# Second stage by token tile: unit order, the last fold of context values, and the tail

### What is the reference?

```python
x = _layernorm(x + _L0_attn_ref(x, ...))
x = _layernorm(x + _L0_xattn_ref(x, ctx_2048, mask, ...))      # the second stage
x = _layernorm(x + _L0_ffn_ref(x, ...))
...
def _L0_xattn_ref(hidden_states, encoder_hidden_states, attention_mask, Wq, bq, Wk, bk, Wv, bv, Wo, qn_w, kn_w):
    q = (hidden_states @ Wq + bq).reshape(b, s, 16, 128).transpose(0, 2, 1, 3)
    k = (encoder_hidden_states @ Wk + bk).reshape(b, se, 4, 128).transpose(0, 2, 1, 3)
    v = (encoder_hidden_states @ Wv + bv).reshape(b, se, 4, 128).transpose(0, 2, 1, 3)
    k, v = jnp.repeat(k, 4, axis=1), jnp.repeat(v, 4, axis=1)
    q, k = _rmsnorm(q, qn_w), _rmsnorm(k, kn_w)
    scores = jnp.einsum('bhsd,bhed->bhse', q, k) * scale + attention_mask[:, None, :, :]
    probs = jax.nn.softmax(scores, axis=-1)
    out = jnp.einsum('bhse,bhed->bhsd', probs, v)
    return out.transpose(0, 2, 1, 3).reshape(b, s, 16 * 128) @ Wo
```

### What does the change do?

Unit i becomes tile i // 4 and quad i % 4: all four quads of tile 0 first, then those of tile 1. The fold of quad 3's values moves from ahead of the first projection to behind the scores of unit 1. The turn of the second tile of the previous norm moves behind `project(0)`. From unit 6 on, TensorE, ScalarE and VectorE have a written-out order; the last scores go to a query bank; the norm sums and applies tile 0, then tile 1, where it summed both first. `project_part` of the later fold (L1371) is placed at other points of that tail. GpSimd's list is unchanged: root of unit 0, split of quad 3, root of unit 1, and so on.

```diff
@@ -646,6 +646,7 @@
     kbank, vbank, VALUES = kvbank[0:KEYS, :], kvbank[KEYS:P, :], slice(KEYS, P)
     vwbank = b[2:4]
     UNITS = QUADS * TILES
+    score = lambda i: qbank[0] if i == UNITS - 1 else scorebank
     k, v, ksq = (a.cut(KV * HD) for _ in range(3))
     kss, kms, krms = (a.cut(KV) for _ in range(3))
 
@@ -684,7 +685,7 @@
 
     splits, xs = st.splits, st.xs
     for g, s in enumerate((WV_SLOT, QK_SLOTS[0], QK_SLOTS[1], WO_SLOTS[0])):
-        splits.add("ca_wq", g, d["ca_wq"][g], s, q_projected, TILES * (g + 1))
+        splits.add("ca_wq", g, d["ca_wq"][g], s, q_projected, QUADS + g + 1)
     ring.add("ca_wk", 0, d["ca_wk"], kv_projected, 1)
     ring.add("ca_wv", 0, d["ca_wv"], kv_projected, 1)
     for g in range(QUADS):
@@ -765,14 +766,14 @@
 
     def tensor(pe):
         def project(i):
-            g, t = divmod(i, TILES)
+            t, g = divmod(i, QUADS)
             if t == 0:
                 pe.wait_ge(*splits.arrival("ca_wq", g))
             w = splits.parts("ca_wq", g, DC, BANK)
             if i >= 2:
                 pe.wait_ge(q_ready, i - 1)
             for c, k, m, first, end in passes():
-                last = pe.matmul(qbank[t][:, :], xs[:, k, c, tile_cols(t)], w[:, m, c, :], start=first, stop=end)
+                last = pe.matmul(qbank[i % 2][:, :], xs[:, k, c, tile_cols(t)], w[:, m, c, :], start=first, stop=end)
             last.then_inc(q_projected, 1)
 
         def turn_q(i):
@@ -785,12 +786,12 @@
 
         def scores(i):
             pe.wait_ge(qT_ready, i + 1)
-            if i:
+            if i == 0:
+                pe.wait_ge(kT_ready, 1)
+            elif i < UNITS - 1:
                 pe.wait_ge(scaled, i)
-            else:
-                pe.wait_ge(kT_ready, 1)
             for j in range(QUAD):
-                last = pe.matmul(scorebank[:, tile_cols(j)], qT[i % 2][:, j, :], kT[:, i // TILES, :],
+                last = pe.matmul(score(i)[:, tile_cols(j)], qT[i % 2][:, j, :], kT[:, i % QUADS, :],
                                  start=True, stop=True)
             last.then_inc(scored, 1)
 
@@ -816,30 +817,40 @@
             fold_values(pe, g)
         before.tensor_turn(pe, 0)
         turn_keys(pe, k, slice(0, KEYS), kturn, k_normed, k_turned)
+        pe.wait_ge(k_biased, 1)
+        pe.wait_ge(st.xs_lo, 2)
+        project(0)
         before.tensor_turn(pe, 1)
-        fold_values(pe, 3)
-        pe.wait_ge(k_biased, 1)
-        for i in range(TILES):
-            pe.wait_ge(st.xs_lo, i + 2)
-            project(i)
-        pe.wait_ge(vw_ready, QUADS)
-        for i in range(UNITS + 2):
-            if i < UNITS:
-                turn_q(i)
-            if i + 2 < UNITS:
-                project(i + 2)
-            if i < UNITS:
-                scores(i)
+        project(1)
+        pe.wait_ge(vw_ready, 3)
+        pe.wait_ge(st.xs_lo, 3)
+        for i in range(UNITS - 2):
+            turn_q(i)
+            project(i + 2)
+            scores(i)
+            if i == 1:
+                fold_values(pe, 3)
             if i == 2:
                 pe.wait_ge(before.summed, before.end)
-            if 2 <= i < UNITS:
+            if i == 4:
+                pe.wait_ge(vw_ready, QUADS)
+            if i >= 2:
                 project_out(i - 2)
-            if i >= UNITS - 1 and i - UNITS + 1 < DC:
-                st.fold.tensor_project_part(pe, 0, i - UNITS + 1)
-            if 1 <= i <= UNITS:
+            if i:
                 turn_probs(i - 1)
-            if i >= UNITS:
-                project_out(i - 2)
+        turn_q(UNITS - 2)
+        project_out(UNITS - 4)
+        scores(UNITS - 2)
+        turn_q(UNITS - 1)
+        st.fold.tensor_project_part(pe, 0, 0)
+        scores(UNITS - 1)
+        turn_probs(UNITS - 3)
+        project_out(UNITS - 3)
+        turn_probs(UNITS - 2)
+        st.fold.tensor_project_part(pe, 0, 1)
+        turn_probs(UNITS - 1)
+        project_out(UNITS - 2)
+        project_out(UNITS - 1)
 
     def scalar(act):
         def squares(i):
@@ -870,8 +881,10 @@
 
         def keep_probsT(i):
             act.wait_ge(turned, i + 1)
-            if i >= 2:
-                act.wait_ge(out_done, i - 1)
+            if i == QUADS + 1:
+                act.wait_ge(n.out_ready, n.base + 1)
+            elif i >= 2:
+                act.wait_ge(out_done, i - 1 if i <= QUADS else i - 2)
             act.activation(probsT[i % 2][:, :, :], pairbank[:, 0:2 * P].rearrange("p (h n) -> p h n", h=2),
                            ACT.Copy).then_inc(probsT_ready, 1)
 
@@ -897,24 +910,31 @@
         act.wait_ge(k_turned, 1)
         act.activation(kT[:, :, 0:KEYS], kturn[:, 0:KV * KEYS].rearrange("p (g k) -> p g k", g=KV), ACT.Copy,
                        scale=gain).then_inc(kT_ready, 1)
-        keep_folded(3)
         squares(0)
-        for i in range(UNITS + 2):
-            if i < UNITS:
-                keep_qT(i)
-            if i == UNITS:
-                exps(i - 1)
+        for i in range(UNITS - 2):
+            keep_qT(i)
             if i >= 2:
                 keep_probsT(i - 2)
-            if 1 <= i < UNITS:
+            if i:
                 exps(i - 1)
             if i + 1 < UNITS - 2:
                 squares(i + 1)
+            if i == 1:
+                keep_folded(3)
+        keep_probsT(UNITS - 4)
+        keep_qT(UNITS - 2)
+        exps(UNITS - 3)
+        keep_qT(UNITS - 1)
+        exps(UNITS - 2)
+        keep_probsT(UNITS - 3)
+        exps(UNITS - 1)
+        keep_probsT(UNITS - 2)
+        keep_probsT(UNITS - 1)
         st.fold.scalar_project(act, 0)
 
     def vector(dve):
         def keep_q(i):
-            g = i // TILES
+            g = i % QUADS
             dve.wait_ge(q_projected, i + 1)
             if i >= 2:
                 dve.wait_ge(q_turned, i - 1)
@@ -943,8 +963,8 @@
             if i >= 2:
                 dve.wait_ge(exp_ready, i - 1)
             for j in range(QUAD):
-                last = dve.scalar_tensor_tensor(cells[s][:, j, :], scorebank[:, j * P:j * P + KEYS],
-                                                qrms[s][:, j:j + 1], amask[:, i % TILES, :], ALU.mult, ALU.add)
+                last = dve.scalar_tensor_tensor(cells[s][:, j, :], score(i)[:, j * P:j * P + KEYS],
+                                                qrms[s][:, j:j + 1], amask[:, i // QUADS, :], ALU.mult, ALU.add)
             last.then_inc(scaled, 1)
             dve.wait_ge(scaled, i + 1)
             dve.tensor_reduce(negmax[s], cells[s][:, :, :], X_AXIS, ALU.max, negate=True).then_inc(max_ready, 1)
@@ -971,15 +991,17 @@
             if UNITS - 2 <= i + 1 < UNITS:
                 squares(i + 1)
                 mean_squares(i + 1)
-            if i == UNITS - 1:
+            if UNITS - 2 <= i < UNITS:
                 scale_scores(i)
             if i:
                 normalise(i - 1)
-            if i < UNITS - 1:
+            if i < UNITS - 2:
                 scale_scores(i)
             if i + 1 < UNITS - 2:
                 mean_squares(i + 1)
-        n.vector(dve)
+        for t in range(TILES):
+            n.vector_sum(dve, t)
+            n.vector_apply(dve, t)
 
     def gpsimd(pool):
         for i in range(UNITS):
```

### What did one profiled run look like?

One profiled execution on the slowest core, in us unless ns is written; L12 is line 12 of the kernel. 1 busy time (PEld: TensorE's weight loads), 2 busy tenths in 40 slices (PEclk: granted clock), 3 DMA queues, 4 the chain that ended last, 5 costly groups with the idle time before them and its releaser, 6 DMA issues.

```text
span 243.9 us, 4128 instructions; the slowest of 8 cores (240.7 to 243.9 us)
## 1 busy us (share of the span) xinstructions
PE 222.4 (91%) x1349; PEld 177.6 (73%) x1350; DVE 152.5 (63%) x477; ACT 131.5 (54%) x423; POOL 95.2 (39%) x69
## 2 busy tenths in 40 slices
PE   7899999999999889989889989799989798899992
PEld 4568999999999475878764655457746565799991
DVE  0298666666756765665965599549997657633222
ACT  1544634653663456789665569523274676784220
POOL 1056644534640751623310325019324000399900
PEclk9988988898999999999999999999999999999999
DMA  5999999552241250069963120027097079920000
GB/s 144 281 277 320 177 305 336 137 171 88 89 138 38 86 172 1 3 191 264 286 247 118 61 89 0 3 97 270 32 293 279 2 239 290 332 110 3 0 0 22
DMA packets 10677, 36.52 MB, mean 150 GB/s; under 512 B 2080, under 2 KB 2976, under 8 KB 9504
## 3 DMA queue, kind: packets, MB, share of 16 engines
q1 hardware_dynamic: 10656, 36.26, 47.9%
HBM read 36.13 MB, written 0.13 MB: 149 GB/s over the span
## 4 chain that ended last, share of the span: by engine, by line
PE 50%; DVE 20%; POOL 9%; ACT 9%; issue 6%; DMA 3%; SPq 1%; POOLq 0%; DVEq 0%; ACTq 0%
PE bank L417 9%; POOL rounded L1934 8%; PE bank L775 4%; PE banks4to L473 4%; PE bank L426 3%; DMA ring<-in_sa_qk 3%; PE banks4to L462 3%; PE banks4to L442 3%; PE banks4to L793 2%; PE banks4to L451 2%; DVE area_a L1533 2%; PE banks4to L441 2%; PE bank L1079 2%; ACT area_c L1805 2%; DVE area_a L1542 1%
## 5 line engine op out<-in xcount | busy, mean ns | idle before, releaser
L197 POOL TENSOR_TENSOR rounded<-ring,rounded 128x1024 fp32r<-128x1024 f32 (+1 forms) x18 | 41.6, 2312 | 47.5 <-DVE rounded L179 35.5
L417 PE MATMUL bank<-xs,rounded 128*128 128x256 f32 x168 | 26.3, 309 | 0.0
L417 PEld LDWEIGHTS bank<-xs,rounded 128*128 128x128 f32 x168 | 23.3, 205 | 0.9
L303 POOL TENSOR_TENSOR rstd<-vareps,minus_half 128x1 f32<-128x1 f32 x8 | 4.6, 577 | 49.3 <-DVE vareps L283 28.4
L534 ACT ACTIVATE area_a<-area_a 128x128 f32<-128x128 f32 (+1 forms) x32 | 14.3, 449 | 13.4 <-DVE area_a L575 13.4
L541 ACT ACTIVATE area_a<-banks4to 128x384 f32<-128x384 f32 x16 | 7.8, 490 | 19.9 <-PE banks4to L451 19.9
L2066 DVE SCALAR_TENSOR_TENSOR area_c<-banks4to,area_c 128x96 f32<-128x96 f32 x32 | 7.9, 311 | 16.7 <-ACT area_c L2023 16.7
L1934 POOL TENSOR_TENSOR rounded<-area_a,rounded 128x768 fp32r<-128x768 f32 x10 | 18.0, 1854 | 0.0
L989 POOL TENSOR_TENSOR area_b<-area_b,minus_half 128x4 f32<-128x4 f32 x8 | 8.1, 1009 | 20.1 <-DVE area_b L937 20.0
L473 PE MATMUL banks4to<-rounded 128*128 128x256 f32 x96 | 14.8, 292 | 0.4 <-DVE rounded L595 0.4
L473 PEld LDWEIGHTS banks4to<-rounded 128*128 128x128 f32 x96 | 13.4, 198 | 1.9 <-POOL rounded L197 0.8
(11 more groups left out here) (274 smaller groups left out, 572.7 us busy)
## 6 DMA issues: line engine op xcount, KB each, us to landing
area_a<-in_ex_w SPq DMA_DIRECT2D x5, 1152.0 KB, 15.3
ring<-in_sa_qk SPq DMA_DIRECT2D x7, 512.0 KB, 13.3
ring<-in_fa_wqo SPq DMA_DIRECT2D x7, 512.0 KB, 10.0
area_b<-in_ex_w SPq DMA_DIRECT2D x3, 1152.0 KB, 9.8
ring<-in_sa_wv SPq DMA_DIRECT2D x4, 512.0 KB, 11.4
ring<-in_sa_wo SPq DMA_DIRECT2D x4, 512.0 KB, 12.5
ring<-in_ca_wq SPq DMA_DIRECT2D x4, 512.0 KB, 4.3
ring<-in_ca_wo SPq DMA_DIRECT2D x4, 512.0 KB, 3.4
```

What stands on the lines that cost most here:

```text
L197: pool.tensor_tensor(self.slots[s][:, 1, part], self.ring.weights(name, index, SLOT)[:, part], self.slots[s][:, 0, part], ALU.subtract).th ...
L417: last = pe.matmul(dst, w[:, k, s, r, c, :], xs[:, m, c, :], start=first, stop=end)
```

### How long did it take before?

| what | us |
|---|---|
| median of 3 runs, slowest core | 245.1 |
| the profiled execution | 246.04 |
| span of its slowest core (of 240.7 to 243.9) | 243.9 |
| TensorE busy in that span | 222.4 (91%) |
| VectorE, ScalarE, GpSimd busy | 152.5, 131.5, 95.2 |
| granted TensorE clock, 90 to 244 us | 1.00 |

### What did the forecast say?

The prediction took TensorE to set the second stage's pace, so only its waits could yield: head 1.5 us lost, tail 1.8 gained, 0.3 net, passed on by later stages, giving 244.8 us; range 243.9 to 245.7 us.

### Faster or slower?

Run time stayed within half a per cent, up by 0.38%.

The changed kernel took 246.1 us where the kernel before took 245.1 (medians of 20 runs each); the ratio is 1.0038 with a 95% interval of 1.0020 to 1.0057, so 0.5 to 1.4 us slower. The forecast was 244.8 us. The ratios here, and the cores counted over runs, leave out the runs in which the cores of one die ran at a lower clock throughout (two of the changed kernel's 20, 259.0 and 263.3 us); the medians are over all runs.

A forecast was written before the change was run, and what follows sets the result against it.

The forecast's parts named there:

- The waits that it built on: Second stage: a reordering can win only where TensorE waits, at the stage's start, in its tail and in the norm behind.
- the gain in the norm behind the tail: Last output to second tile's turn: 3.7 us before, about 2.9 with one tile's chain, so about 0.9 us gained.
- The middle: Middle units of the second stage: same work per unit, TensorE busy throughout 110 to 120 us, no change expected.
- The head: Second stage's start: TensorE waits about 1.7 us for quad 3's split, ending near 103.5 us; about 1.5 us lost.
- an old wait: Head: TensorE's 0.82 us wait before turning unit 0's probabilities at 105.11 us, which the moved fold was to fill.
- The tail: Second stage's end and the norm behind it: shorter waits, about 0.9 us, and norm, about 0.9 more; 1.8 us gained.
- two waits that shrink: Tail: waits for turned queries (0.69 us) and probabilities (0.95 us) shrink behind other matmuls and separate score banks, about 0.9 us.
- The strongest way to the other side: ScalarE's tail exponentials, ahead of turned-probability copies, delay last outputs; tail gains only 0.9 us, total 245.7 us; slower: chance 0.22.

### Why was the prediction wrong: the head lost 1.8 us and the tail gave back only 1.3?

The forecast was 244.8 us, 0.3 below the time before, in a range of 243.9 to 245.7; measured were 246.1 us and a ratio of 1.0038 (1.0020 to 1.0057). The waits that it built on exist, one of those in the tail apart, and two terms of the sum were mis-sized, both in favour of the change: the loss in the head, and the gain in the norm behind the tail.

**The main cause.** By token tile, unit 3 needs quad 3's weights, and GpSimd splits them only behind the first root of the stage. TensorE has finished unit 1's turn and stands 1.49 us idle until the 2.35 us split ends. With nothing changed but that split, moved ahead of the first root together with VectorE's rounding that feeds it, the head (from the previous norm's first turn to the last query projection) fell from 26.6 to 24.8 us, and the kernel took 0.9917 (0.9888 to 0.9946) of the time before. The same move in the old unit order changed neither head nor tail. So the whole of the head's loss was this one wait.

**The middle, no change expected.** It was so: TensorE is busy for all of 110 to 120 us, and stages 3 to 5 take 25.3, 33.5 and 13.3 us in both kernels, so they pass on what the second stage wins or loses, as forecast.

**The head, 1.5 us expected, 1.8 measured.** The prediction placed the wait, and the end of the split, rightly (it gave 103.5 us; counted from the same mark it was 103.4). It put the turn of unit 0's probabilities at 106.8 us against 105.11 before. By its own numbers that is 1.7 us, and it entered 1.5 in the sum. Measured from the same mark it was 1.79 us. The step that failed is that subtraction, and the belief that 0.82 us of an old wait, filled by the fold, was a discount on the loss. The old wait had hidden nothing new: the kernel with the split ahead of the root shows a head of 24.8 us with the fold in its new place, equal to the old 24.75, so moving the fold and the second tile's turn was worth nothing and the wait was paid in full. From the start of unit 1's turn to the start of the next projection the changed kernel takes 2.09 us and the one with the split ahead of the root 0.36, so the stop is 1.73 us long in full: the loss, but for 0.1 us.

**The tail, 1.8 us expected, 1.3 measured** (18.0 to 16.7 us, from the last query projection to the third stage's first projection). The forecast had two parts. The first was 0.9 us from two waits that shrink, 0.69 us for turned queries and 0.95 us for probabilities: counted from unit 6's query turn, the last two units' outputs begin 1.07 us earlier (9.02 against 10.09 us), so its size was right. Its working was half luck. The 0.95 us were idle time of the weight loads; TensorE's matmuls ran until 128.82 us there and stood for under 0.1 us. What went is the query wait of 0.69 us and a second one of 0.69 us ahead of it, at 121.96 us, which the forecast did not count; a new wait of 0.47 us takes part of that back. The second part, 3.7 us from the last output to the second tile's turn that become 2.9, is the step that failed. The 3.7 us were counted from 131.83 us, the start of VectorE's sum of tile 0, where the text ahead also ends the units; but the last output, that of tile 1, ended at 132.66, about 0.8 us later, beside that sum. From the modelled end of tile 1's output to its turn it was 2.9 us before (132.66 to 135.56) and is 2.5 us now (131.39 to 133.90), a gain of 0.4 in place of 0.9. Another 0.1 us is lost behind the turn, where ScalarE copies tile 0's columns only at 134.23 us, behind a copy for the fifth stage's fold. With the tail of the kernel before put back, the tail took 17.75 us and the kernel 1.0068 of the time before; so the new tail order is worth 1.05 us and the unit order alone 0.25.

**The sum.** 1.8 lost less 1.3 won is 0.5 us slower in the stage, where 0.3 us faster was forecast. Put into the forecast, the measured terms give 245.6 us. The measured whole is 0.9 us slower, with an interval from 0.5 to 1.4. The rest, if it is one, stays open. In the profiled executions the last stage took 36.8 to 36.9 us in place of 35.4 in two of eight cores after, one of eight before, in each with a granted clock below 1.00 there, and such cores occur in every kernel of this study. That the new unit order makes them more frequent is not borne out: in later runs, where such a core shows a mean granted clock of 0.991 or less over its span, it was 16 of 80 cores with the fold put into the wait and 12 of 56 with the split ahead of the root, against 34 of 176 and 37 of 152 for the kernel before on the same chips. The clock of 0.81 in parts of the first stage, ahead of everything that was changed, is another possible source; how it differs between the 20 runs of either kernel is not shown.

**The strongest way to the other side** was put in the wrong place. It was to be ScalarE's order in the tail. The exponentials cost the outputs next to nothing there. In the new wait of 0.47 us ahead of unit 5's output ScalarE begins the copy at 125.92 us, 0.03 us behind the modelled end of the turn that it copies; the wait is there because TensorE has no other work between that turn and its output. The outputs still came 1.07 us earlier; the side was decided by the size of the head's wait.

### What carries over to other kernels?

When loops are exchanged, list what each early unit now needs that only a late unit needed before, and where its producer stands in its own engine's list; a 2.4 us helper behind a 1.0 us root was harmless under unit 6 and cost 1.8 us under unit 3, and moving it into the same engine's idle time won everything back. Sum a forecast from the same mark in both kernels, and count a chain behind two results from the later one. Before work is moved into an engine's idle time, look at what the other engines do in that time, not only at the gap.

### What did the hardware show that was not expected?

GpSimd's split and a VectorE `tensor_scalar` from SBUF to SBUF did not run beside each other in these traces. With the split started 0.07 us ahead of it, the apply of 128x256 took 2.43 us in place of 0.41 and ended 0.15 us behind the split. Even in the changed kernel one small `tensor_scalar` (L957, 128x4) took 0.63 us in place of 0.16, ending with the split, while beside a split a reduction kept its 0.42 us, and so did, in the kernel with the split ahead of the first root, a subtraction with one input in PSUM its 0.43 us:

```profile
99.01 2.35 POOL L197 TENSOR_TENSOR rounded<-ring,rounded 128x1024 fp32r<-128x1024 f32 x1
...
100.43 0.42 DVE L970 TENSOR_REDUCE area_b<-area_b 128x4 f32<-128x256 f32 x1
100.76 0.63 DVE L957 TENSOR_SCALAR area_b<-area_b 128x4 f32<-128x4 f32 x1
```

The Trainium skill, "SBUF — State Buffer", section "Who interferes with whom", says that VectorE and GpSimd share one pair of ports as an exclusive lock, that `tensor_scalar` in a two-port mode takes it and that the one that comes second "**fully blocks**", while `tensor_reduce` never contends. These traces agree on which one waits and on the reduction. That the apply ended only 0.15 us behind the split, less than the 0.41 us that it takes alone, no run here explains.

TensorE's clock fell in most cores in or behind a wait of 1.86 us, where it had stayed up behind the 1.49 us of the changed kernel. With the split during the norm, the granted clock went to between 0.50 and 0.69 in the three microseconds from 94 to 97 us in seven of eight cores and stayed at 1.00 in the eighth; with the change as it was, it stayed at 1.00 in all eight from 90 to 130 us. From 91 to 94 us TensorE was busy for 1.1 to 1.3 us in all eight cores, the one that kept its clock among them. The fall cost the other seven 1.2 to 2.5 us of head beside the one that kept its clock. The Trainium skill, "TensorE: Matmul & The Clock Gate", section "What's actually happening", names 1.2 and 2.4 GHz as the two states of this clock; the 0.50 of four of those cores fits the lower one. That the same wait lets one core keep its clock is seen here.
